# Causal attention with unnormalised probabilities and transposed reciprocal sums

**Trace summary.** How to read it: one execution, slowest core, us unless ns; L and a number is a source line. 1 busy time by engine, 2 the same in 40 slices (tenths; PEclk the granted TensorE clock), 3 DMA queues, 4 the chain that set the end, 5 groups by cost and what they waited for, 6 DMA issues and landing times. The chain is left out here.

```text
span 2173.5 us, 49405 instructions
## 1 busy us (share of the span) xinstructions
PE 1974.4 (91%) x16242; PEld 1540.6 (71%) x16242; DVE 1730.8 (80%) x3866; ACT 1335.7 (61%) x3638; POOL 317.5 (15%) x358
## 2 busy tenths in 40 slices
PE   5878888888779999999999999999999978999999
PEld 3446666666657777777777777777777767888888
DVE  6878888888778989899999999999999956444444
ACT  1116667767468787878787878787878753222222
POOL 2313433443210101010101010101010100000000
PEclk9989999999689999999999999999999999999999
DMA  1000000000111010101010101010101020000000
GB/s 55 1 1 2 1 0 0 0 0 0 39 39 40 21 39 19 39 19 39 19 39 19 39 19 39 19 39 19 39 19 39 19 71 22 6 10 6 5 5 10
DMA packets 19125, 46.35 MB, mean 21 GB/s; under 512 B 2041, under 2 KB 12418, under 8 KB 14850
## 3 DMA queue, kind: packets, MB, share of 16 engines
q1 hardware_dynamic: 19074, 45.70, 8.8%
HBM read 9.00 MB, written 2.10 MB: 5 GB/s over the span
## 5 line engine op out<-in xcount | busy, mean ns | idle before, releaser
L1136 DVE TENSOR_REDUCE smin<-psum 128x1 f32<-128x1024 f32 (+7 forms) x512 | 384.7, 751 | 37.2 <-PE psum L1049 33.1
L1217 ACT ACTIVATE prob_long<-psum,smin 128x1024 f32<-128x1024 f32 (+3 forms) x256 | 244.3, 954 | 180.4 <-DVE smin L1136 178.8
L1047 PE MATMUL psum<-ks,qs 128*128 128x512 f32 (+3 forms) x768 | 296.6, 386 | 19.0 <-ACT prob_long L1217 17.4
L625 ACT ACTIVATE prob<-psum,smin 128x128 f32<-128x128 f32 x512 | 183.2, 385 | 148.0 <-DVE smin L574 148.0
L1369 ACT ACTIVATE sg<-psum 128x512 f32<-128x512 f32 x160 | 95.4, 597 | 269.8 <-PE psum L1322 231.3
L1048 PE MATMUL psum<-ksw,qs 128*128 128x512 f32 (+3 forms) x768 | 256.8, 347 | 0.0
L1378 DVE TENSOR_TENSOR g<-sg,psum 128x512 f32<-128x512 f32 x160 | 109.3, 684 | 180.4 <-ACT sg L1369 179.5
L1058 PE MATMUL psum<-ident,prob_long 128*128 128x128 f32 x1664 | 228.3, 275 | 1.2 <-ACT probT_long L1226 1.2
L1072 PE MATMUL psum<-probT_long,v 128*64 128x256 f32 (+1 forms) x1792 | 193.9, 367 | 0.4 <-ACT probT_long L1226 0.2
L1047 PEld LDWEIGHTS psum<-ks,qs 128*128 128x128 f32 x768 | 145.2, 189 | 59.4 <-ACT prob_long L1217 39.9
L1058 PEld LDWEIGHTS psum<-ident,prob_long 128*128 128x128 f32 x1664 | 177.8, 141 | 12.2 <-issue 10.8
(11 more groups left out here) (201 smaller groups left out, 4438.4 us busy)
## 6 DMA issues: line engine op xcount, KB each, us to landing
ksw<-ks SPq DMA_DIRECT2D x66, 512.0 KB, 5.4
out_x<-x SPq DMA_DIRECT2D x8, 256.0 KB, 2.3
ewraw<-in_w1T SPq DMA_DIRECT2D x4, 256.0 KB, 4.5
ewraw<-in_w3T SPq DMA_DIRECT2D x4, 256.0 KB, 5.0
w2s<-in_w2T SPq DMA_DIRECT2D x2, 512.0 KB, 6.2
x<-in_x SPq DMA_DIRECT2D x1, 512.0 KB, 3.8
we<-in_We SPq DMA_DIRECT2D x1, 512.0 KB
wraw<-in_w_qT SPq DMA_DIRECT2D x1, 512.0 KB, 4.1
```

What stands on the lines that cost most here:

```text
L625: last = nc.scalar.activation(prob[:, h, :], bS[g % 2][:, (h % Q4) * P:(h % Q4 + 1) * P], ACT.Exp, bias=smin[:, h:h + 1], scale=-1.0, accu ...
L1047: nc.tensor.matmul(bS[j % 2][:, o:e], qs[:, u, h, q], ks[:, u, h, o:e], start=True, stop=False, skip_group_check=True)
L1136: nc.vector.tensor_reduce(smin[:, j:j + 1], bS[j % 2][:, 0:(qt + 1) * P], AX.X, ALU.min).then_inc(smin_ready, 1)
L1217: nc.scalar.activation(prob[j % 2][:, j % NP // 2, 0:n], bS[j % 2][:, 0:n], ACT.Exp, bias=smin[:, j:j + 1], scale=-1.0, accum_out=sums[:, ...
```

**Starting point.**

| | before |
|---|---|
| median of 3 executions | 2170.76 us (2169.03 to 2171.59) |
| profiled execution, span | 2173.5 us |
| mean granted clock of TensorE in it | 0.972 of full speed |
| TensorE matmul busy | 1974.4 us (91%) |
| VectorE busy | 1730.8 us (80%) |
| ScalarE busy | 1335.7 us (61%) |
| GpSimd busy | 317.5 us (15%) |

**Reference program.**

```python
def _L1_attn_ref(x, w_q, w_k, w_v, w_o):
    import jax, jax.numpy as jnp
    import numpy as np
    B, S, D = (2, 256, 128)
    H, DQ, DV = (16, 64, 64)
    b, s, d = x.shape
    q = jnp.einsum('bsd,hqd->bhsq', x, w_q)
    k = jnp.einsum('bsd,hqd->bhsq', x, w_k)
    v = jnp.einsum('bsd,hvd->bhsv', x, w_v)
    scores = jnp.einsum('bhsq,bhtq->bhst', q, k)
    causal = jnp.triu(jnp.ones((s, s), dtype=bool), k=1)
    masked = jnp.where(causal, -jnp.inf, scores)
    dq = w_q.shape[1]
    weights = jax.nn.softmax(masked / jnp.sqrt(jnp.float32(dq)), axis=-1)
    out = jnp.einsum('bhst,bhtv->bhsv', weights, v)
    cat = out.transpose(0, 2, 1, 3).reshape(b, s, -1)
    return jnp.einsum('bsf,df->bsd', cat, w_o)
```

**Patch.** The probabilities stay as the exponential leaves them, and the transposes wait for the exponential itself. VectorE takes the reciprocal of the sums for two query tiles and both heads at once, 128 x 4. GpSimd multiplies them with a tile of ones, which makes every value stand 64 times in a row (128 x 256), and TensorE transposes this in two pieces into the free half of bank bO, behind the products. ScalarE, which copied the products before, now copies that half to SBUF, and VectorE multiplies the products with it into oT. GpSimd's staging stands between these widenings in its program.

```diff
--- before.py
+++ after.py
@@ -929,15 +929,17 @@
         raw = sb("raw", [P, 2, 512])
         ksw = sb("ksw", [P, 2, 2, S], F32R)
         v = sb("v", [P, 2, TB, P])
-        smin = sb("smin1", [P, UN]); sums = sb("sums1", [P, UN]); recip = sb("recip1", [P, UN])
+        smin = sb("smin1", [P, UN]); sums = sb("sums1", [P, TB, 2]); recip = sb("recip1", [P, TB, 2])
+        scale = sb("scale1", [P, 2 * P])
+        wide = sb("wide1", [P, TP, 2, 2, D1]); ones = sb("ones1", [P, 2, 2, D1])
         prob = [sb("prob_long", [P, 2, S]), sb("prob_short", [P, 2, HB * P])]
         probT = [sb("probT_short", [P, 2, HB, 2, P]), sb("probT_long", [P, 2, TB, 2, P])]
         oT = sb("oT1", [P, 2, S])
 
         (staged, proj_done, kept, hi_ready, lo_ready, swapped, v_ready, s_done, smin_ready,
-         exp_done, recip_ready, p_ready, pT_done, pT_act, pT_dve, o_done, o_out, y_done, x_done) = sems(
+         exp_done, recip_ready, ones_ready, wide_ready, pT_done, pT_act, pT_dve, o_done, scale_out, o_out, y_done, x_done) = sems(
             nc, ctx, "staged proj_done kept hi_ready lo_ready swapped v_ready s_done smin_ready "
-            "exp_done recip_ready p_ready pT_done pT_act pT_dve o_done o_out y_done x_done")
+            "exp_done recip_ready ones_ready wide_ready pT_done pT_act pT_dve o_done scale_out o_out y_done x_done")
 
         bS = [core.psum[:, 0:2, :].rearrange("p a c -> p (a c)"), core.bank[2]]
         bP = [core.psum[:, 4:6, :].rearrange("p a c -> p (a c)"), core.bank[3]]
@@ -981,9 +983,25 @@
 
         @block.gpsimd
         def _(pool):
-            def step(it, u):
+            def widen(it, n):
+
+                ts = slice(2 * TPAIRS[n], 2 * TPAIRS[n] + 2)
+                pool.wait_ge(recip_ready, TP * it + n + 1)
+                after(pool, o_done, TP * (it - 1) + n + 1)
+                nc.gpsimd.tensor_tensor(wide[:, TPAIRS[n]], bc(recip[:, ts, :], 3, D1), ones[:], ALU.mult).then_inc(wide_ready, 1)
+
+            def stage(it, of):
                 pool.wait_ge(proj_done, 6 * (it + 1))
-                emit_stage(nc, m, batch_of(nxt(it)), pair_of(nxt(it))).then_inc(staged, 1)
+                emit_stage(nc, m, batch_of(of), pair_of(of)).then_inc(staged, 1)
+
+            def step(it, u):
+                for n in range(TP):
+                    if n == TP // 2:
+                        stage(it + 1, (it + 2) % N)
+                    widen(it, n)
+            nc.gpsimd.memset(ones[:], 1.0).then_inc(ones_ready, 1)
+            pool.wait_ge(ones_ready, 1)
+            stage(0, 1)
             steps(pool, N, step)
 
         @block.tensor
@@ -1050,7 +1068,7 @@
 
             def turn(it, u, j):
                 qt, h = UNITS[j]
-                pe.wait_ge(p_ready, UN * it + j + 1)
+                pe.wait_ge(exp_done, UN * it + j + 1)
                 after(pe, pT_act, UN * it + j - 1)
                 for k in range(qt + 1):
                     if k == HB:
@@ -1072,6 +1090,9 @@
                         last = nc.tensor.matmul(bO[h * D1:(h + 1) * D1, t * P:2 * P], v[:, u, k, h * D1:(h + 1) * D1],
                                                 turned[:, h, k, t:2, :].rearrange("p t q -> p (t q)"),
                                                 start=(k == 0), stop=(k == qt + 1), skip_group_check=True)
+                pe.wait_ge(wide_ready, TP * it + n + 1)
+                for t in range(2):
+                    last = nc.tensor.transpose(bO[:, (2 + t) * P:(3 + t) * P], wide[:, qt // 2, t].rearrange("p h d -> p (h d)"), core.ident[:])
                 last.then_inc(o_done, 1)
 
             def slot(it, u, j):
@@ -1135,13 +1156,17 @@
                 dve.wait_ge(s_done, UN * it + j + 1)
                 nc.vector.tensor_reduce(smin[:, j:j + 1], bS[j % 2][:, 0:(qt + 1) * P], AX.X, ALU.min).then_inc(smin_ready, 1)
 
-            def normalise(it, u, j):
-                qt, h = UNITS[j]
-                dve.wait_ge(exp_done, UN * it + j + 1)
-                nc.vector.reciprocal(recip[:, j:j + 1], sums[:, j:j + 1]).then_inc(recip_ready, 1)
-                dve.wait_ge(recip_ready, UN * it + j + 1)
-                p = prob[j % 2][:, j % NP // 2, 0:(qt + 1) * P]
-                nc.vector.tensor_scalar(p, p, recip[:, j:j + 1], None, ALU.mult).then_inc(p_ready, 1)
+            def reciprocals(it, n):
+                ts = slice(2 * TPAIRS[n], 2 * TPAIRS[n] + 2)
+                dve.wait_ge(exp_done, UN * it + LAST[n] + 1)
+                after(dve, wide_ready, TP * (it - 1) + n + 1)
+                nc.vector.reciprocal(recip[:, ts, :], sums[:, ts, :]).then_inc(recip_ready, 1)
+
+            def keep_output(it, u, n):
+                dve.wait_ge(scale_out, TP * it + n + 1)
+                after(dve, y_done, 2 * it - 2)
+                o = TPAIRS[n] * 2 * P
+                nc.vector.tensor_tensor(oT[:, u, o:o + 2 * P], bO[:, 0:2 * P], scale[:], ALU.mult).then_inc(o_out, 1)
 
             def evict(it, u, j):
                 qt, h = UNITS[j]
@@ -1156,12 +1181,17 @@
             def slot(it, u, j):
                 if j < UN:
                     smallest(it, u, j)
-                old = entered(it, u, j, 1)
-                if old and old[2] < UN:
-                    normalise(*old)
+                old = entered(it, u, j, 2)
+                n = complete(old)
+                if n is not None:
+                    reciprocals(old[0], n)
                 old = entered(it, u, j, TURN)
                 if old and old[2] < UN:
                     evict(*old)
+                old = entered(it, u, j, KEEP)
+                n = complete(old)
+                if n is not None:
+                    keep_output(old[0], old[1], n)
                 for n in DVE_SLOTS:
                     if DVE_SLOTS[n] == j:
                         extra(it, u, n)
@@ -1170,7 +1200,7 @@
                 for j in range(UN):
                     slot(it, u, j)
             steps(dve, N, step)
-            for j in range(UN, UN + VALUES):
+            for j in range(UN, UN + KEEP):
                 slot(N - 1, 1, j)
             add_output(N - 1, 0)
             add_output(N - 1, 1)
@@ -1215,7 +1245,7 @@
                 act.wait_ge(smin_ready, UN * it + j + 1)
                 after(act, pT_done, UN * it + j + 1 - NP)
                 nc.scalar.activation(prob[j % 2][:, j % NP // 2, 0:n], bS[j % 2][:, 0:n], ACT.Exp, bias=smin[:, j:j + 1], scale=-1.0,
-                                     accum_out=sums[:, j:j + 1]).then_inc(exp_done, 1)
+                                     accum_out=sums[:, qt, h:h + 1]).then_inc(exp_done, 1)
 
             def evict(it, u, j):
                 qt, h = UNITS[j]
@@ -1226,11 +1256,10 @@
                 nc.scalar.activation(probT[qt // HB][:, h, 0:k, qt % 2, :], bP[j % 2][:, 0:k * P].rearrange("p (k q) -> p k q", q=P),
                                      ACT.Copy).then_inc(pT_act, 1)
 
-            def keep_output(it, u, n):
+            def keep_scale(it, u, n):
                 act.wait_ge(o_done, TP * it + n + 1)
-                after(act, y_done, 2 * it - 2)
-                o = TPAIRS[n] * 2 * P
-                nc.scalar.activation(oT[:, u, o:o + 2 * P], bO[:, 0:2 * P], ACT.Copy).then_inc(o_out, 1)
+                after(act, o_out, TP * it + n)
+                nc.scalar.activation(scale[:], bO[:, 2 * P:4 * P], ACT.Copy).then_inc(scale_out, 1)
 
             def slot(it, u, j):
                 for n in range(4):
@@ -1244,7 +1273,7 @@
                 old = entered(it, u, j, KEEP)
                 n = complete(old)
                 if n is not None:
-                    keep_output(old[0], old[1], n)
+                    keep_scale(old[0], old[1], n)
                 old = entered(it, u, j, TURN)
                 if old and old[2] < UN:
                     evict(*old)
```

More of the change, by code:

```diff
@@ L983, in _ @@
         def _(pool):
-            def step(it, u):
-                pool.wait_ge(proj_done, 6 * (it + 1))
-                emit_stage(nc, m, batch_of(nxt(it)), pair_of(nxt(it))).then_inc(staged, 1)
+            def widen(it, n):
[4 more added lines that the diff above has]
+            def stage(it, of):
+                pool.wait_ge(proj_done, 6 * (it + 1))
+                emit_stage(nc, m, batch_of(of), pair_of(of)).then_inc(staged, 1)
+            def step(it, u):
+                for n in range(TP):
[5 more added lines that the diff above has]
+            stage(0, 1)
             steps(pool, N, step)
```

**Predicted.** The prediction took TensorE to bound the stage. Transposes of 35 us less 16 us given back made 19 us, with a small bank share taken off by cheaper transposes: 2186 us, between 2160 and 2212.

**Effect.** The kernel now needs 2.2% more time.

The changed kernel takes 2217.51 us (median of 4, 2214.51 to 2227.07) against 2171.18 us (median of 4) for the kernel before on the same chip; the ratio is 1.0215 with a 95% interval of 1.0188 to 1.0242. It is slower by about 46 us. In the traces one step of the loop, from one of GpSimd's long additions (L774, one a step) to the next and averaged over 20 steps, lasts 36.18 us before and 37.60 us after; the 1.42 us more are 45 us over 32 steps, so the loss lies in this loop. The measured time lies outside the predicted range of 2160 to 2212 us.

The account below looks back on a forecast made before the run.

Parts of the forecast that it names:

- What bounds the stage: Second attention: TensorE, busy 96.1 us in 100, is the bound; work taken from VectorE counts only where TensorE waits for it.
- The price of the transposes: TensorE: eight added 128x128 transposes a step at 0.137 us each, 1.1 us a step, cost 35 us over 32 steps.
- cheaper transposes: TensorE: back to back the added transposes may cost somewhat less than 0.137 us each, taking some off the 19 us.
- The relief of VectorE: Logits' 0.44 us wait a step for a late exponential goes, VectorE being a division or two ahead; 16 us with restart.
- The multiplication on VectorE: Four multiplications of 128x256 a step, 0.42 us each, replace sixteen divisions, leaving VectorE about 6 us of slack a step.
- the later release of the output bank: Products' bank wait: release over ScalarE then VectorE adds 0.4 us, but both reach it earlier; 0 to 6 us lost.

**Why the prediction was wrong.**

The direction was right and the size was not: 15 us slower was forecast, with at most 2212 us, and the kernel became 46 us slower, 2217.5 us. The main cause of the miss is VectorE's program order: a multiplication that waits there holds back a subtraction that was ready. With the changed kernel's multiplication moved behind the subtraction of its slot, and nothing else altered, it took 2185.1 us, 32 us less and inside the range. The transposes, which were forecast, cost another 28 to 31 us, and 12 us came back. That 2185.1 us is within 1 us of the 2186 us forecast is in part luck: two errors, in the price of the transposes and in the relief, cancel there.

**What bounds the stage: right.** TensorE was taken for the bound, so that relief of VectorE would count only where TensorE waits. VectorE's busy time fell from 91 to 65 us in 100 us of the loop and the kernel became slower. The Trainium skill (Perfetto Trace Analysis, Optimization Strategy) says to find the gaps of the engine that one optimizes for and what blocks it there; in this trace that leads from TensorE's gap of 0.86 us over two engines to VectorE, which by its busy time is an engine with room.

**The price of the transposes: too high by a tenth to a fifth.** Eight a step were put at 35 us, from the busy time of such transposes, 0.137 us each. Taking them out of the changed kernel gave back 31 us, or 28 us with the multiplication behind the subtraction: 0.11 to 0.12 us each over 256 of them. Added alone to the kernel before they cost 23 us, since the logits' wait for the exponential took in a part, 0.22 us a step or 7 us over 32 steps. The prediction's terms, 35 less 16 and 0 to 6 us for the bank, give 19 to 25 us more; the 15 us that it forecast took off 4 to 10 us for cheaper transposes without a figure, and 4 to 7 us is what they came to.

**The relief of VectorE: right nearly in size, its cause open.** The logits' wait of 0.44 us a step for a late exponential was to go, 16 us in all with a restart. It did: with the transposes left out and the multiplication moved behind the subtraction the kernel took 2157.2 us, 12 us below the 2169.1 us of the kernel before beside it. Its step is 0.50 us shorter, 16 us over 32 steps; where the other 4 us went is not shown. Of the waits in 600 us of trace, that of the logits fell from 8.3 to 0.6 us. At 16.6 and 16.8 steps in those 600 us that is 0.46 us a step, or 15 us over 32 steps; the longer wait for the bank takes near 5 us of it back. Where nothing holds them up, the logits of the changed kernel begin 0.25 us ahead of the modelled end of the transposes before them (1310.48 against 1309.91 + 0.82), an overlap that the wait had cost as well; so 0.46 + 0.25 - 0.15 us a step stand against the 0.50 us measured. The prediction put the relief down to VectorE being ahead by a division or two, and that isn't shown. After the change the subtraction ahead of that minimum began 1.34 us before its logits were done, where it had been 0.54 us; but it also took 1.54 us where it had taken 3.23 us, as a long addition of GpSimd no longer fell on it. Either is more than the wait, and no run separates them, so the agreement in size may be luck.

**The multiplication on VectorE: the step that failed.** The prediction said that both engines are reached earlier, and counted 0 to 6 us for the later release of the output bank. For the bank itself that holds: TensorE's wait there grew by about 0.14 us a step, near 5 us. What it left out is what stands behind the multiplication on VectorE. An engine with slack isn't free to go on: once it has reached the multiplication it waits for products, transposes and ScalarE's copy, 1.71 us at the place of each step where a subtraction stands behind it. The subtraction behind it, which was ready, is held back, and with it the next minimum; ScalarE waits 1.23 us for that minimum and copies a projection late, and TensorE waits 0.86 us for the copy, 27 us over 32 steps. With the multiplication moved, this projection begins 0.16 us ahead of the modelled end of the matmuls before it, and the wait loses that overlap too: 1.02 us a step, 33 us over 32 steps, against 30 to 32 us by the runs. A wait of 1.23 us at another place of the step stayed with the multiplication moved, and no ready work stood behind it. In the kernel before ScalarE itself copied the products, and no work of VectorE stood behind that.

The loss is thus made of three parts: 2169 - 12 for the relief + 28 for the transposes + 32 for the order is 2217 us. Each is the difference of one kernel to the next, so this sum closes by itself; what tests it is the other order of taking the parts away, which gave 31 us for the transposes and 30 us for the order. The range was too narrow because the one wait that it allowed the new dependency was TensorE's own at the bank; it held none that spreads over VectorE and ScalarE to another matmul.

The widening on GpSimd, which also was new, is not the cause of the loss: the kernel that took 2157.2 us, less than the one before, has it too.

**What to carry to other kernels.**

When an operation moves to another engine, look up what stands behind it in that engine's program, and when its last input arrives: it stalls everything behind it, however much idle time the engine's share shows. Put work that is ready ahead of the instruction that waits; here the order of two pieces of VectorE's program was worth 30 to 32 us, as much as the whole added matmul work (28 to 31 us). And count what an added transpose costs on a full TensorE before trading it for work on an engine that isn't the bound.

**What the runs showed of the hardware.**

VectorE's subtractions and GpSimd's work on SBUF hold each other up, and in these traces who starts first matters. In the kernel before, two subtractions that began at 1324.04 took 3.23 us beside an addition of 2.36 us that GpSimd had begun at 1323.65; at 1312.24, with GpSimd idle, two took 1.39 us. The logits were done at 1324.58, and their minimum began only behind the subtractions:

```profile
1323.65 2.36 POOL L774 TENSOR_TENSOR xsb<-xh,xl 128x1024 f32 x1
...
1324.35 0.23 PE L1049 MATMUL psum<-causal,identb 128*128 128x128 bf16 x1
...
1327.18 0.95 DVE L1136 TENSOR_REDUCE smin<-psum 128x1 f32<-128x768 f32 x1
```

After the change GpSimd comes to its staging later, behind a widening, and its casts fall beside the same pair; the timeline shows two casts of 0.75 us and then two of 0.29 us:

```profile
1304.66 0.61 POOL L991 TENSOR_TENSOR wide<-recip,ones 128x256 f32<-128x256 f32 x1 [1.38 <-DVE recip L1163]
...
1304.97 1.54 DVE L1136 TENSOR_TENSOR qs<-raw,qs 64x512 fp32r<-64x512 f32 x2
1305.21 0.75 POOL L772 CAST ws<-wkh 128x128 fp32r x1
...
1305.91 0.76 POOL L772 CAST ws<-wkl 128x128 fp32r x1
1306.08 0.23 PE L1067 MATMUL psum<-causal,identb 128*128 128x128 bf16 x1
...
1306.63 0.29 POOL L772 CAST ws<-wqh 128x128 fp32r x1
1306.87 0.29 POOL L772 CAST ws<-wql 128x128 fp32r x1
1307.12 2.35 POOL L774 TENSOR_TENSOR xsb<-xh,xl 128x1024 f32 x1
```

The subtractions began at 1304.97 and took 1.54 us for the two, so the long addition no longer fell on them. The Trainium skill (SBUF — State Buffer, SBUF: two separate sides) has VectorE and GpSimd share a port pair under an exclusive lock, contended for by a VectorE operation with two SBUF inputs and a GpSimd operation that reads SBUF, which the first to start holds for its whole instruction; the 3.23 against 1.54 us, and the casts that last longer until the subtractions end, agree with it. So a part or all of the relief of the logits' wait may come from this shift and not from the divisions taken away; no run separates the two.
